# An eigensolver in a graph network: a search that takes its power of two one row early and rescales in two parts, and Householder steps of one and two tiles with another order of work

**Profile.** How to read it: one execution, slowest core, us unless ns; L and a number is a source line. 1 busy time by engine, 2 the same in 40 slices (tenths; PEclk the granted TensorE clock), 3 DMA queues, 4 the chain that set the end, 5 groups by cost and what they waited for, 6 DMA issues and landing times. The chain is left out here.

```text
span 9428.0 us, 329059 instructions
## 1 busy us (share of the span) xinstructions
PE 5999.5 (64%) x137424; PEld 4052.0 (43%) x137424; DVE 6835.7 (73%) x32993; ACT 2558.8 (27%) x7301; POOL 1158.8 (12%) x5161
## 2 busy tenths in 40 slices
PE   5695888777878787777777777434333330036956
PEld 2364555555666666556666655101000000033446
DVE  3566666776777877777777777888888889964055
ACT  1441111111111111111111112466656560010046
POOL 0000111111222222222222222000000000000000
PEclk8898999999999989877665555555555555569989
DMA  1000000000000000000000000000000000000000
GB/s 37 1 1 20 4 4 4 4 4 4 4 4 4 4 4 4 4 4 4 4 4 4 4 3 3 1 0 0 0 0 0 0 0 0 0 0 0 1 19 19
DMA packets 24643, 42.56 MB, mean 5 GB/s; under 512 B 2464, under 2 KB 20128, under 8 KB 23200
## 3 DMA queue, kind: packets, MB, share of 16 engines
q1 hardware_dynamic: 23200, 21.70, 0.7%
HBM read 17.50 MB, written 4.19 MB: 2 GB/s over the span
## 5 line engine op out<-in xcount | busy, mean ns | idle before, releaser
L289 PE MATMUL tri_y<-L 128*32 128x256 f32 (+7 forms) x36792 | 1946.6, 344 | 9.6 <-issue 7.9
L289 PEld LDWEIGHTS tri_y<-L 128*32 128x32 f32 x36792 | 1202.5, 122 | 222.8 <-issue 45.1
L1398 PE MATMUL ev_pairs<-ev_sgn,ident 128*128 128x448 bf16 x1024 | 428.6, 574 | 675.5 <-ACT ev_sgn L1363 675.5
L364 ACT ACTIVATE tri_mu<-tri_ring,tri_tiny 128x1 f32<-128x1 f32 x1022 | 267.4, 262 | 2154.8 <-PE tri_ring L272 2154.8
L366 ACT ACTIVATE tri_sM<-tri_half_M,tri_s 128x8 f32<-128x8 f32 (+7 forms) x1022 | 304.2, 298 | 1832.2 <-DVE tri_s L468 1832.2
L314 PE MATMUL tri_ring<-ident 128*128 128x128 bf16 x7414 | 750.3, 268 | 1.1 <-issue 1.0
L272 PE MATMUL tri_k<-tri_kp,tri_half 128*32 128x1 f32 x8176 | 264.5, 189 | 763.0 <-DVE tri_x L476 759.6
L1507 DVE SCALAR_TENSOR_TENSOR ev_seq<-ev_seq,ev_rowG,ev_u 128x112 f32<-128x112 f32 x2048 | 685.4, 335 | 80.9
L314 PEld LDWEIGHTS tri_ring<-ident 128*128 128x128 bf16 x7414 | 582.2, 121 | 170.9 <-issue 155.1
L1502 DVE TENSOR_TENSOR ev_u<-ev_shifted,ev_seq 128x112 f32<-128x112 f32 x2048 | 561.9, 274 | 111.8 <-DVE ev_seq L1517 17.4
L272 PEld LDWEIGHTS tri_k<-tri_kp,tri_half 128*32 128x32 f32 x8176 | 177.4, 120 | 1044.3 <-DVE tri_x L476 1043.0
(11 more groups left out here) (616 smaller groups left out, 13390.1 us busy)
## 6 DMA issues: line engine op xcount, KB each, us to landing
adj<-in_adj_dram SPq DMA_DIRECT2D x12, 1024.0 KB, 8.2
x<-in_x_dram SPq DMA_DIRECT2D x8, 512.0 KB, 7.2
out_dram<-x SPq DMA_DIRECT2D x8, 512.0 KB, 6.6
gcn_w<-in_L_gnn_W_dram SPq DMA_DIRECT2D x2, 128.0 KB, 2.1
spec_w<-in_L_gnn_W_dram SPq DMA_DIRECT2D x2, 64.0 KB, 1.8
dot_wt<-in_L_gnn_W_dram SPq DMA_DIRECT2D x1, 64.0 KB, 1.7
dot_rows<-in_L_gnn_b_lin_dram SPq DMA_DIRECT2D x1, 64.0 KB, 2.8
dot_rows<-in_L_gnn_b_dram SPq DMA_DIRECT2D x1, 64.0 KB, 3.7
```

The costliest lines, as they stand in the source:

```text
L289: last = nc.tensor.matmul(y[32 * g:32 * g + 32, 0:T * 32], A[:, b + t, XC:XC + 1].broadcast_to([P, 32]), cols, start=(t == 0), stop=(t == ...
L364: nc.scalar.activation(mu[:, :], sigma, ACT.Sqrt, bias=tiny[:, :]).then_inc(root_ready, 1)
L1398: last = nc.tensor.matmul(sums[h], S["ident16"][:, :], sgn[:, h * (GRP // 2) + k:(h + 1) * (GRP // 2) + k, :].rearrange("p s w -> p (s w)" ...
```

**Timings so far.**

| what | value |
|---|---|
| median of 3 runs | 9420.81 us |
| profiled execution | 9429.72 us, span 9428.0 us |
| busy, share of the span | PE 64%, PEld 43%, DVE 73%, ACT 27%, POOL 12% |
| steps | 1022, from 842.7 us into the span to 5934.9 us |
| groups of the search | 256, from 5972.0 us to 7777.6 us |
| granted TensorE clock, as a share of full speed | 0.69 from 4350 to 4850 us, 0.50 from 4920 to 5400, 5460 to 5930 and 5990 to 7700 us |

**Computes.**

```python
h = relu(layernorm(x)); x = x + L0_gnn_ref(h, adj, ...)    # graph convolution
h = relu(layernorm(x)); x = x + L1_gnn_ref(h, adj, ...)    # dot-product attention
h = relu(layernorm(x)); x = x + L2_gnn_ref(h, adj, ...)    # spectral layer, below
h = relu(layernorm(x)); x = x + L3_gnn_ref(h, adj, ...)    # graph attention

def L2_gnn_ref(features, A, W1, b1, W2, b2):               # A is 1024 x 1024, float32
    deg = sum(A, 0) + sum(A, 1) - diagonal(A)
    d_inv_sqrt = where(deg > 0, rsqrt(deg), 0.0)
    L_norm = d_inv_sqrt[:, None] * (diag(deg) - A) * d_inv_sqrt[None, :]
    _, U = eigh(L_norm)
    h = relu(einsum('mn,bnd->bmd', U.T, features) @ W1 + b1)
    return einsum('nm,bmd->bnd', U, h @ W2 + b2)
```

**Modification.** In the search the maximum is taken over a group's seventh and eighth rows, counted from the row that it begins with, instead of its last two, and is issued before the last row's second instruction. The bit operation follows, then the product that the next group's first instruction needs, and then the other product. The copy that releases ScalarE moves behind the next group's first instruction, and the wait for the shifted points moves from the first to the sixth row of a group.

In steps of one and two tiles (`few`) `kappa` no longer comes from a VectorE product with a sum: TensorE multiplies `gx` by t directly, in T times four matmuls, and the sum for w likewise from `gx` and a scaled t (`zh`) that ScalarE makes. The factor s4 goes into vm on ScalarE (`vmc`) and into q on VectorE. `fl` is made before the root arrives, from a second copy of sigma. GpSimd adds the row sum to the matrix column, and the multiplications of the identity are left out. In steps of up to three tiles the norm of the next x comes right behind x, before w; with three tiles the first tile's product goes before sigma. In the longer steps only the order of a few instructions differs.

The diff, cut to its core:

```diff
+FILL = {6: 8, 5: 10, 4: 10, 3: 10}
...
+        few = lambda T: T <= 2
+        norm_first = lambda T: T <= 3
+        idle = lambda T: FILL.get(T, 0)
...
+                        if few(T):
+                            pool.wait_ge(fl_ready, r + 1)
+                            nc.gpsimd.tensor_scalar(fB[:, b:NT], half_M[:, s, 0:T], fl[:, s:s + 1], None, ALU.mult).then_inc(pool_step, 1)
+                            pool.wait_ge(pool_step, 3 * r + 1)
+                            nc.gpsimd.tensor_tensor(nB[:, b:NT], fB[:, b:NT], half_M[:, s, 0:T], ALU.subtract).then_inc(pool_step, 1)
+                            if s:
+                                pool.wait_ge(sum_ready, r + 1 if s0 else r)
+                                nc.gpsimd.tensor_tensor(col, Cw[:, b:NT, s], rowsum[:, b:NT], ALU.add).then_inc(Bn_ready, 1)
+                                pool.wait_ge(Bn_ready, r + 1 if s0 else r)
+                            pool.wait_ge(pool_step, 3 * r + 2)
+                            nc.gpsimd.tensor_tensor(Bc[:, b:NT], nB[:, b:NT], col, ALU.mult).then_inc(pool_step, 1)
...
-                        early = 0 if T < 4 else 1
-                        for t in range(early):
-                            product(t)
+                        first = T if T <= 2 else 1
+                        if not few(T):
+                            for t in range(first):
+                                product(t)
                         pe.wait_ge(norm_part, r + 1)
                         four(sigma, ones[:, 0:32], part[:, :]).then_inc(norm_ready, 1)
+                        if few(T):
+                            four(sigma_v, ones[:, 0:32], part[:, :]).then_inc(norm_again, 1)
+                            for t in range(first):
+                                product(t)
...
-                        for t in range(early, T):
+                        for t in range(first, T):
                             product(t)
-                        if T <= 6:
-                            for _ in range(8 if T == 6 else 10):
-                                nc.tensor.matmul(ring[3][:, 0:P], S["ident16"][:, :], S["ident16"][:, :], start=True, stop=True)
-                        pe.wait_ge(kappa_part, r + 1)
-                        four(kappa(s), half[:, 0:32], kp[:, :]).then_inc(kappa_ready, 1)
-                        four(c_sum, half[:, 0:32], kp[:, :], stop=False)
+                        for _ in range(idle(T)):
+                            nc.tensor.matmul(ring[3][:, 0:P], S["ident16"][:, :], S["ident16"][:, :], start=True, stop=True)
+                        if few(T):
+                            pe.wait_ge(t_ready, r + 1)
+                            pe.wait_ge(gx_ready, r + 1)
+                            tm = t1 if s else tr[:, 0:NT * 32].rearrange("p (t m) -> p t m", m=32)[:, :, 0]
+                            t0 = b if s else 0
+                            for t in range(T):
+                                last = four(kappa(s), gx[:, b + t:b + t + 1].broadcast_to([P, 32]), tm[:, t0 + t:t0 + t + 1], start=(t == 0), stop=(t == T - 1))
+                            last.then_inc(kappa_ready, 1)
+                            pe.wait_ge(zh_ready, r + 1)
+                            for t in range(T):
+                                four(c_sum, gx[:, b + t:b + t + 1].broadcast_to([P, 32]), zh[:, b + t:b + t + 1], start=(t == 0), stop=False)
+                        else:
...
-                        act.wait_ge(s4_ready, r + 1)
-                        nc.scalar.activation(sM[:, b:NT], half_M[:, s, 0:T], ACT.Copy, scale=s4[:, s:s + 1]).then_inc(sM_ready, 1)
+                        if not few(T):
+                            act.wait_ge(s4_ready, r + 1)
+                            nc.scalar.activation(sM[:, b:NT], half_M[:, s, 0:T], ACT.Copy, scale=s4[:, s, 0:1]).then_inc(sM_ready, 1)
+                        else:
+                            act.wait_ge(fl_ready, r + 1)
+                            nc.scalar.activation(Cf[:, b:NT], Cw[:, b:NT, s], ACT.Copy, scale=fl[:, s:s + 1]).then_inc(Cf_ready, 1)
+                        act.wait_ge(inv_ready, r + 1)
                         act.wait_ge(xm_ready, r + 1)
-                        act.wait_ge(inv_ready, r + 1)
                         nc.scalar.activation(vm[:, b:NT], xm[:, b:NT], ACT.Copy, scale=inv[:, 1:2]).then_inc(vm_ready, 1)
+                        if few(T):
+                            act.wait_ge(s4_ready, r + 1)
+                            act.wait_ge(vm_ready, r + 1)
+                            nc.scalar.activation(vmc[:, b:NT], vm[:, b:NT], ACT.Copy, scale=s4[:, s, 1:2]).then_inc(vmc_ready, 1)
+                            tm = t1[:, b:NT] if s else tr[:, 0:T * 32].rearrange("p (t m) -> p t m", m=32)[:, :, 0]
+                            act.wait_ge(t_ready, r + 1)
+                            nc.scalar.activation(zh[:, b:NT], tm, ACT.Copy, scale=s4[:, s, 1:2]).then_inc(zh_ready, 1)
...
+                    def norm(r):
+                        if r:
+                            dve.wait_ge(x_ready, r)
+                        X = xcol(b)
+                        V_.tensor_tensor_reduce(out=x2[:, act_t], in0=X, in1=X, scale=1.0, scalar=0.0, op0=ALU.mult, op1=ALU.add,
+                                                accum_out=part[:, 0:1]).then_inc(norm_part, 1)
+                    if norm_first(T):
+                        norm(0)
...
+                        if few(T):
+                            pre = r + 1 if s0 else r
+                            dve.wait_ge(pivot_ready, r + 1)
+                            k_sg = mark(V_.tensor_scalar(sg[:, :], pivot(s)[:, 1:2], 0.0, -0.5, ALU.is_ge, ALU.add))
+                            dve.wait_ge(norm_again, r + 1)
+                            V_.tensor_scalar(f1, pivot(s)[:, 1:2], pivot(s)[:, 1:2], sigma_v, ALU.mult, ALU.is_lt).then_inc(fl_ready, 1)
+                            dve.wait_ge(root_ready, r + 1)
+                            kk = mark(V_.reciprocal(rt[:, :], mu[:, :]))
+                            if s:
+                                dve.wait_ge(rows_ready, pre)
+                                k_b = mark(V_.tensor_tensor(c3(prodb), v_w(b)[:, :, :, 0:s], spread(rows(s)), ALU.mult))
+                            after(kk)
+                            kk = mark(V_.scalar_tensor_tensor(out=S2[:, :], in0=rt[:, :], scalar=sigma_v, in1=mu[:, :], op0=ALU.mult, op1=ALU.add))
+                            if s:
+                                dve.wait_ge(coefs_ready, pre)
+                                k_c = mark(V_.tensor_tensor(c3(prodc), v_w(b)[:, :, :, 0:s], spread(coefs(s)), ALU.mult))
+                            after(kk)
+                            after(k_sg)
+                            kk = mark(V_.scalar_tensor_tensor(out=pair[:, s, :], in0=S2[:, :].broadcast_to([P, 2]), scalar=sg[:, :], in1=pivot(s), op0=ALU.mult, op1=ALU.add))
+                            if s:
+                                after(k_b)
+                                V_.tensor_reduce(rowsum[:, act_t], c3(prodb), mybir.AxisListType.XY, ALU.add).then_inc(sum_ready, 1)
+                                after(k_c)
+                                k_c = mark(V_.tensor_reduce(corr[:, act_t], c3(prodc), mybir.AxisListType.XY, ALU.add))
+                            after(kk)
+                            V_.reciprocal(inv[:, :], pair[:, s, :]).then_inc(inv_ready, 1)
                             dve.wait_ge(mv_ready, r + 1)
+                            ins = V_.transpose(tr[:, 0:T * 32], y[:, 0:T * 32])
+                            if s:
+                                k_t = mark(ins)
+                            else:
+                                ins.then_inc(t_ready, 1)
+                            dve.wait_ge(inv_ready, r + 1)
+                            V_.scalar_tensor_tensor(out=gx[:, act_t], in0=X, scalar=inv[:, 0:1], in1=H_, op0=ALU.mult, op1=ALU.add).then_inc(gx_ready, 1)
+                            if s:
+                                after(k_t)
+                                after(k_c)
+                                V_.tensor_tensor(tm, trc, corr[:, act_t], ALU.add).then_inc(t_ready, 1)
+                            dve.wait_ge(fl_ready, r + 1)
+                            V_.scalar_tensor_tensor(out=s4[:, s, :], in0=one_half[:, :], scalar=inv[:, 0:1], in1=f1.broadcast_to([P, 2]), op0=ALU.mult, op1=ALU.mult).then_inc(s4_ready, 1)
+                            dve.wait_ge(t_ready, r + 1)
+                            kk = mark(V_.tensor_tensor(qa[:, act_t], tm, Mw[:, s, 0:T], ALU.mult))
+                            dve.wait_ge(Cf_ready, r + 1)
+                            if s:
+                                dve.wait_ge(sum_ready, pre)
+                                k_f = mark(V_.scalar_tensor_tensor(out=q1[:, act_t], in0=rowsum[:, act_t], scalar=f1, in1=Cf[:, act_t], op0=ALU.mult, op1=ALU.add))
+                                colf = q1[:, act_t]
+                            else:
+                                colf = Cf[:, act_t]
```

(100 more changed lines are left out.)

109 lines of the change are left out of this document (78 added, 31 removed).

**Predicted.** The prediction took the length of chains of short dependent VectorE instructions, not busy time, as the bound. Savings of 85, 153 and 16 us summed to 254 us, giving 9166 us; it expected 9170 us, range 9095 to 9265 us.

**After the run.** The kernel now needs 2.2% less time.

The changed kernel takes 9205.95 us (median of 4 runs, 9200.27 to 9224.03), the kernel before 9417.58 us (median of 4, 9412.58 to 9423.52): a ratio of 0.9778, with a 95% interval of 0.9761 to 0.9795. The profiled execution took 9224.03 us, with a span of 9222.3 us.

The account below looks back on a forecast made before the run.

Parts of the forecast that it names:

- The search: End of a group in the search: 1.78 us becomes 1.42, saving 0.36, taken as 0.33 over 256 groups, 85 us.
- a wait for ScalarE: Sixth row of a search group: ScalarE's shifts end about when it asks, so the 0.36 us saving becomes 0.33.
- Steps of one tile: Reciprocal-to-reciprocal chain, one-tile steps: 0.6 us saved a step, 153 us over 255 steps of one and two tiles.
- The early norm: Steps of one and two tiles: the next norm comes about 0.15 us earlier behind x.
- Steps of two tiles: Chain of 3.87 us between reciprocals: x at about 1.9 us instead of 2.58, 0.6 us saved a step.
- the rows of w arriving later: Steps of one and two tiles: a cost set against the earlier x, with no size of its own.
- Steps of three tiles: Three-tile steps gain 0.13 us each by the early norm, over 128 steps about 16 us.
- Leaving out the identity products: Steps of one and two tiles: costs nothing, as the granted clock is already 0.50 there.
- The strongest way to the other side: w's sum behind ScalarE's scalings delays next sigma and row products on TensorE: 0.7 us more per short step, 9515 us.

**Why the prediction was right, and which terms were off.**

The forecast was 9170 us with a range of 9095 to 9265 us; 9206 us came out. The main cause of the 212 us is that two chains of short VectorE instructions became shorter: the search by 93 us, the steps of one and two tiles by 116 us. VectorE was busy 87% of the search and 77% of those steps before; what was taken away is time on the chain, in which an instruction waited for the one before it or stood behind work that it did not need.

**The search, forecast 85 us, measured 93 us: right, for the reason given.** The forecast put the maximum of two rows into the gap between the two instructions of the last row and reckoned 1.42 us for the end of a group (from the last row's first instruction to the next group's), where it had read 1.78; it is 1.36. With the maximum alone put back over the last two rows, a group took 6.70 us as before the change (6.69) and the kernel 9311 us instead of 9206. So the rescaling in two parts, the later copy and the later wait for ScalarE are together worth nothing by themselves. Two sizes were off and nearly cancel. The 1.78 us hold for the first of the four passes alone, and the mean before was 1.85, so the end of a group became 0.49 us shorter and not 0.36. Of that the sixth row, where the forecast took off 0.03 us for a wait for ScalarE, takes back 0.09 (0.40 instead of 0.31 us between its two instructions). This is no lateness of ScalarE: it is the same in every group, however early ScalarE was done, and the kernel before lost as much at the start of a group in three passes of four.

The Trainium skill, page "VectorE: DVE Perf Modes", section "Rules for kernel authors", says of chained VectorE instructions that their number should be brought down, and not the semaphores between them. Here the measurement says otherwise: a group has one instruction more than before (the rescaling became two), and is 0.38 us shorter, because one of them no longer waits for its neighbour. The same page, section "The DRAIN you can't avoid", adds that a next instruction that isn't held starts earlier, before the one ahead of it has emptied; the trace agrees, with a maximum that starts 0.19 us behind the start of a 0.27 us instruction that it doesn't need. An instruction that needs the result, and waits for it by a semaphore, starts 0.31 us behind.

**Steps of one tile, forecast 0.6 us a step, measured 0.65: right, in part by luck.** The forecast had x 0.68 us sooner behind the reciprocal (about 1.9 us instead of the 2.58 of a two-tile step), the norm 0.15 us closer to x, and some 0.2 us of costs against that. With one tile x came 0.54 us sooner (1.97 us instead of 2.51), the norm 0.14 us closer, and from the norm to the next reciprocal only 0.02 us was lost: the gain at x and the costs were both put too high. Most of the gain is won before t: t stands at 1.12 us instead of 1.60. By the order of the instructions that is because the flag is made while the root is awaited, GpSimd adds the row sum, and the factor s4 and gx no longer stand ahead of the transpose; no run undoes these three one by one. From t to x there is little to see (0.85 us instead of 0.91), yet kappa on TensorE is what lets s4 stand behind t: with kappa from VectorE again, in the new order, t to x took 1.24 us on the mean, the one-tile step 3.50 us instead of 3.12, and the kernel 9292 us. How much would remain of that with s4 put ahead of t again was not tried.

**The early norm, priced at about 0.15 us, is worth 0.35 us and more.** The price was read in the kernel before, where w was ready soon. In the new order w's sum takes a term that VectorE makes right ahead of x and one that ScalarE scales, and it waits for both, so a norm behind w starts 0.61 us behind x instead of 0.26. With the norm behind w again the steps took 3.47 and 4.00 us, the two stages 93.9 us more, and the kernel 9313 us. To undo kappa on TensorE alone cost these stages 87.0 us. Together that is far more than the 116 us that they gained, even with the 26 us added that the matrix product's place cost in two-tile steps (below), so the pieces aren't separate gains: the new order brings x forward and w back from it, and only with the norm ahead of w does the first become time.

**Steps of two tiles, forecast 0.6 us a step, measured 0.31: this term failed.** x was to come 0.68 us sooner and came 0.18 us sooner (2.46 us behind the reciprocal instead of 2.64). The forecast named the rows of w arriving later as a cost, without a size of its own; it did not see that the change puts the matrix product ahead of them. VectorE took up the first row product 0.39 us behind the reciprocal, against 0.09 with one tile. Sixteen weight loads and matmuls of the matrix product stood ahead of it in TensorE's order, and w had ended 0.21 us before its weight load began. With the row product put ahead of the matrix product in two-tile steps, it was taken up at 0.12 us, the stage fell from 486.8 to 460.5 us, 0.21 us a step, and the kernel to 9175 us. That is 0.5 us a step saved against the kernel before, close to the forecast's 0.6; so the matrix product's place is most of what failed, and the rest stays open.

The Trainium skill, page "TensorE: Matmul & The Clock Gate", section "The mechanism", states that matmuls start and end strictly in program order. The trace agrees: the sixteen matmuls of the matrix product start at 5121.31 us, and the row product's follow at 5121.72, though w was ready at 5121.40.

**Steps of three tiles, forecast 16 us, measured 0.2 us: this term failed, for a kindred reason.** The norm did come 0.16 us earlier, 0.12 of it by its place ahead of w, but the change also put the first tile's product ahead of the sum of that norm on TensorE, and from the norm to the next reciprocal it took 1.02 us instead of 0.85. With that product moved back the stage took 526.9 us instead of 543.6, so the earlier norm is worth the 16 us that were forecast for it, and the product ahead of its sum costs as much. A different clock is not the reason: at the same granted clock of 0.50 the way from the norm to the reciprocal was 1.10 us with the product ahead and 0.88 without. The forecast gave this part of the change no price.

**Leaving out the identity products, forecast to cost nothing: right.** With them back in the steps of one and two tiles the two stages took 7 us more, and the granted clock was 0.50 with them and without.

**The strongest way to the other side,** w's sum holding up the next step's sigma, did not come: with the norm ahead of w, sigma's matmul follows the norm (0.06 us behind the reading of its accumulator in a two-tile step). What was held up was the row product, with two tiles alone.

**What to carry to other kernels.**

Price each new place in a queue: when work is brought forward on TensorE, ask which small product that a chain waits for now stands behind it, because a matrix product that shows no wait behind it at one tile cost 0.21 us a step at two tiles (3.59 to 3.38 us when it was moved) and 0.18 us at three (4.04 to 3.86). In a chain of dependent instructions look for an input that is known one link earlier, here a maximum that leaves out the row just being made and takes the one before instead, and let it run in the gap that the chain leaves. And when a rebuilding moves one result forward and another back, test its pieces together: to undo either of two pieces cost 87 and 94 of the 116 us that both stood for. Read a stretch in more than one place before you price it: the end of a group took 1.78 us in one pass and 1.87 in the three others.

**What the runs showed of the hardware.**

In steps of three tiles of the changed kernel the way from the norm to the next reciprocal had two lengths, 1.10 us in 72 steps and 0.88 us in 48. The granted clock tells them apart: it was 0.50 of full speed (1.2 GHz) in all of the first and 1.00 (2.4 GHz) in all of the second. With no tile's product ahead of sigma the two lengths were 0.88 and 0.83 us. So the lower clock cost 0.22 us where a product of eight weight loads and matmuls stood in the chain, and 0.05 us where only sums of one column did.

In steps of two tiles the ten identity products raised the busy time of TensorE's matmuls from 257 to 389 us of 440 us, and the granted clock stayed at 0.50.

In the search a second semaphore wait ahead of one instruction went with 0.09 us more before it (0.40 instead of 0.31 us in the sixth row of every group), though what it waited for had been done for 0.12 to more than 1 us. In the fourth row, which has such a wait too, 128 of 256 groups show no such loss, so the wait is not enough by itself, and the cause stays open.
